# VectorE takes maxima ahead of split remainders, and TensorE adds x2 to the last tile's output

## What was changed

In a q or k projection, VectorE now takes all but the last of the projection's max units ahead of `rest_1`, the last one between `rest_1` and `part_3`, and none behind `part_3`. Before, the first half of them stood between `rest_1` and `part_3`, and the others behind `part_3`. The projections with units are 9 to 19; the q and k ones among them, 11, 13, 14, 17 and 18, have 2, 3, 2, 1 and 3 units.

At the end, TensorE multiplies the second tile's `x2` by the identity into the PSUM banks of the two halves (two banks that the transposes of `x2` used before) behind `experts_down(1)`, and `experts_up` accumulates on top. The first half is copied out and its store issued by ScalarE, the second is copied out by VectorE and stored by SyncE. The first tile is still summed by VectorE.

```diff
 def up_bank(n):
-    return SPARE_BANK if n == len(UPS) - 1 else LATE_BANK + 2 * UPS[n][0]
+    return LATE_BANK if UPS[n][0] == 0 else X2T_BANKS[1][n - 1]
...
-            for n, (i, c0, c1) in enumerate(UPS):
-                sp.wait_ge(s_out, n + 1)
+            for ready, n in ((1, 0), (2, 2)):
+                i, c0, c1 = UPS[n]
+                sp.wait_ge(s_out, ready)
                 sp.dma_start(out[i * P:(i + 1) * P, c0:c1], x2[:, i, c0:c1]).then_inc(s_y, 16)
...
             copy_hwT(1)
+            i, c0, c1 = UPS[1]
+            act.wait_ge(s_up, 2)
+            act.activation(x2[:, i, c0:c1], banks[:, up_bank(1), c0:c1], ACT.Copy).then_inc(s_out_a, 1)
+            act.wait_ge(s_out_a, 1)
+            act.dma_start(out[i * P:(i + 1) * P, c0:c1], x2[:, i, c0:c1]).then_inc(s_y, 16)
...
             for u in range(2, NPROJ):
                 items = AFTER_PROJ[u]
-                half = len(items) // 2
+                for x in items[:-1]:
+                    empty(x)
                 if PROJ[u][0] != "v":
                     rest_1(u)
-                for x in items[:half]:
+                for x in items[-1:]:
                     empty(x)
                 if u == 6:
                     causal_masks()
                 if PROJ[u][0] != "v":
                     part_3(u)
-                for x in items[half:]:
-                    empty(x)
...
             def finish(n):
                 i, c0, c1 = UPS[n]
                 dve.wait_ge(s_up, n + 1)
-                dve.tensor_tensor(out=x2[:, i, c0:c1], in0=banks[:, up_bank(n), c0:c1], in1=x2[:, i, c0:c1],
-                                  op=ALU.add).then_inc(s_out, 1)
+                if i == 0:
+                    dve.tensor_tensor(out=x2[:, i, c0:c1], in0=banks[:, up_bank(n), c0:c1], in1=x2[:, i, c0:c1],
+                                      op=ALU.add).then_inc(s_out, 1)
+                else:
+                    dve.tensor_copy(x2[:, i, c0:c1], banks[:, up_bank(n), c0:c1]).then_inc(s_out, 1)
...
-            for n in range(len(UPS)):
-                finish(n)
+            finish(0)
+            finish(2)
...
-                pe.matmul(banks[:, up_bank(n), c0:c1], hwT[:, i, :], lb_sb[:, c0:c1], start=True, stop=True).then_inc(s_up, 1)
+                pe.matmul(banks[:, up_bank(n), c0:c1], hwT[:, i, :], lb_sb[:, c0:c1], start=(i == 0), stop=True).then_inc(s_up, 1)
+            def carry_over(n):
+                i, c0, c1 = UPS[n]
+                pe.matmul(banks[:, up_bank(n), c0:c1], ident[:, :], x2[:, i, c0:c1], start=True, stop=False)
...
             experts_down(1)
+            for n in range(1, len(UPS)):
+                carry_over(n)
             transpose_gated(1)
             for n in range(1, len(UPS)):
                 experts_up(n)
```

More of the change, by code:

```diff
@@ L349, in block_kernel @@
         s_rt, s_re, s_up, s_out = sem("router_step"), sem("router_exp"), sem("experts_up"), sem("y_ready")
+        s_out_a = sem("y_copied_by_scalar")
         SMALL = 16 * 2
```

## The computation

```python
x = L0_attn_x                                  # (2, 1024, 512)
x = x + attn(layernorm(x))                     # q, k, v with biases, causal softmax, Wo, bo
x = x + ffn(layernorm(x))

# ffn, flat = rows of its input
probs = softmax(flat @ router_w.T + router_b)
topv, topi = top_k(probs, 2)
w = scatter(topi, topv / sum(topv))            # (N, 8)
h = einsum('nd,erd->ner', flat, A)
out = einsum('ner,eor->no', h * w[:, :, None], Bm) * 0.5
```

## Where the time went without the edit

| | us |
|---|---|
| time, median of 3 runs | 165.35 (165.13 to 165.47) |
| profiled execution, its time | 164.24 |
| profiled execution, span of the slowest core | 162.2 |
| PE busy | 142.6 (88%) |
| DVE busy | 110.1 (68%) |
| ACT busy | 79.3 (49%) |
| POOL busy | 45.9 (28%) |

### Profiler output for the unedited kernel

How to read it: one execution, slowest core, us unless ns; L and a number is a source line. 1 busy time by engine, 2 the same in 40 slices (tenths; PEclk the granted TensorE clock), 3 DMA queues, 4 the chain that set the end, 5 groups by cost and what they waited for, 6 DMA issues and landing times.

```text
span 162.2 us, 3550 instructions; the slowest of 8 cores (161.0 to 162.2 us)
## 1 busy us (share of the span) xinstructions
PE 142.6 (88%) x1328; PEld 95.5 (59%) x1328; DVE 110.1 (68%) x295; ACT 79.3 (49%) x152; POOL 45.9 (28%) x110
## 2 busy tenths in 40 slices
PE   0459999999999999995999999999998899999833
PEld 0348777887566765673556554656565676675521
DVE  4779776663996769937999999799972231325452
ACT  3127887843114334123475656584858656673210
POOL 4475936820003200200033222323232630231100
PEclk9999999999999999999999999999999999999985
DMA  7699786548994344436454894000000000000003
GB/s 146 168 324 372 126 245 181 149 132 178 240 232 109 83 124 71 62 46 194 106 161 76 172 236 185 6 2 4 0 4 2 6 0 4 0 4 0 0 7 123
DMA packets 15928, 17.35 MB, mean 107 GB/s; under 512 B 2656, under 2 KB 12384, under 8 KB 15656
## 3 DMA queue, kind: packets, MB, share of 16 engines
q1 hardware_dynamic: 15912, 17.14, 43.0%
HBM read 7.93 MB, written 0.52 MB: 52 GB/s over the span
## 4 chain that ended last, share of the span: by engine, by line
PE 64%; DVE 16%; ACT 9%; DMA 4%; issue 2%; POOL 2%; SPq 1%; DVEq 0%; ACTq 0%
PE banks L960 11%; PE banks L1062 11%; PE banks L1015 9%; PE banks L1047 8%; PE banks L1019 8%; DVE junk L754 6%; PE banks L1070 5%; DMA ks<-in_x 4%; PE banks L1022 4%; DVE mx L757 2%; ACT pt L648 2%; DVE rest L800 2%; PE banks L1108 2%; ACT split L564 2%; PE banks L971 2%
## 5 line engine op out<-in xcount | busy, mean ns | idle before, releaser
L648 ACT ACTIVATE pt<-banks 128x512 f32<-128x512 f32 (+3 forms) x72 | 40.8, 599 | 21.5 <-PE banks L1047 20.7
L754 DVE CUSTOM_DVE_ANT_0 junk<-banks,strip 128x512 bf16<-128x512 f32 x64 | 42.6, 686 | 4.8 <-PE banks L960 4.7
L960 PE MATMUL banks<-ks,qs 96*128 96x512 bf16 x96 | 35.6, 387 | 2.6 <-DVE mx L754 2.4
L523 POOL TENSOR_SCALAR_AFFINE_SELECT pt<-pt 32x128 f32<-32x128 f32 x64 | 19.6, 309 | 58.4 <-ACT pt L648 57.6
L1047 PE MATMUL banks<-qs,ks 106*128 106x128 bf16 (+7 forms) x288 | 27.3, 219 | 1.3 <-ACT pt L648 1.1
L1047 PEld LDWEIGHTS banks<-qs,ks 106*128 106x128 bf16 x288 | 20.5, 98 | 10.6 <-ACT pt L648 2.7
L1062 PE MATMUL banks<-pt,vg 128*32 128x128 f32 (+7 forms) x576 | 23.4, 279 | 0.6 <-POOL pt L523 0.6
L757 DVE TENSOR_REDUCE mx<-banks 128x1 f32<-128x512 f32 x32 | 22.0, 687 | 0.5 <-PE banks L960 0.5
L960 PEld LDWEIGHTS banks<-ks,qs 96*128 96x128 bf16 x96 | 9.1, 97 | 18.5 <-DVE mx L754 10.3
L494 POOL TENSOR_TENSOR w_lo<-ks,w_hi 128x512 fp32r<-128x512 f32 x8 | 10.3, 1283 | 30.0 <-ACT w_hi L548 30.0
L1062 PEld LDWEIGHTS banks<-pt,vg 128*32 128x32 f32 x576 | 12.9, 109 | 6.8 <-issue 2.2
(11 more groups left out here) (95 smaller groups left out, 187.0 us busy)
## 6 DMA issues: line engine op xcount, KB each, us to landing
ks<-split SPq DMA_DIRECT2D x48, 128.0 KB, 3.0
ks<-in_x SPq DMA_DIRECT2D x8, 256.0 KB, 7.3
qs<-split SPq DMA_DIRECT2D x24, 64.0 KB, 2.0
ks<-in_wk SPq DMA_DIRECT2D x4, 256.0 KB, 7.2
ks<-in_wq SPq DMA_DIRECT2D x4, 256.0 KB, 6.3
ks<-in_wv SPq DMA_DIRECT2D x1, 1024.0 KB, 9.5
wo_sb<-in_wo SPq DMA_DIRECT2D x1, 1024.0 KB, 10.6
ks<-k_rows SPq DMA_DIRECT2D x4, 160.0 KB
```

The costliest lines, as they stand in the source:

```text
L523: pool.affine_select(out=blk, in_=blk, compare_op=ALU.is_ge, fill=0.0, base=0, pattern=[[0, HG], [1, OWN]], channel_multiplier=-1).then_in ...
L648: act.activation(dst, src, ACT.Exp, scale=Q_SCALE).then_inc(s_exp, 1)
L754: dve.tensor_tensor_reduce(junk[:, AT[x] % RING, :], ring_bank(x), strip[:, :], 1.0, LOW, ALU.add, ALU.max, dst).then_inc(s_emptied, 1)
L960: pe.matmul(bank, qs[0:TERMS, t, j, i * P:(i + 1) * P], ks(t)[0:TERMS, j, c * CH:(c + 1) * CH], start=True, stop=True).then_inc(s_filled, 1)
```

## Measured

The edit saved 2.5% of the run time.

| | before | after |
|---|---|---|
| time, median | 165.38 us | 161.03 us (160.90 to 161.63) |
| profiled execution, its time | 164.24 | 160.97 |
| span of its slowest core | 162.2 | 159.0 |

The ratio is 0.9747 (0.972 to 0.9774): 4.35 us faster by the medians, 4.2 by the ratio, where 2.15 were forecast. Executions in which a whole die ran at a lower clock are left out of every figure of this document, since they occur in either kernel.

The account below looks back on a forecast made before the run. The ring of three banks was taken to bound TensorE in the late projections, with both engines full afterwards. 165.35 - 1.2 (earlier start) - 0.9 (clock in the tail) = 163.25 us; predicted 163.2 us, range 162.3 to 164.5.

Parts of the forecast that it names:

- Where TensorE waited, and that its wait goes: In projection 19 TensorE waits 1.23 and 0.54 us for a bank; it loses most of this 1.77 us.
- How much is passed on: From projection 18 on, an earlier start passes on only as far as the later of VectorE and TensorE: 1.2 us.
- The sum itself: Whole kernel: 165.35 us less 1.2 and 0.9 us gives 163.25 us.
- The tail: At the end, identity matmuls probably keep TensorE's clock up, 0.9 us counted; copies and ScalarE's help save about nothing.
- The forecast's slower case: Clock still falls; late remainders and third parts hold a projection's bank on one core: 165.85 us; slower given 0.04.

## Review

### Why the prediction was too small

**The main cause.** The new order of VectorE's reads makes the kernel faster, and it does so twice. Alone, with the end of the kernel left as it was, it took the kernel from 165.3 to 161.65 us (ratio 0.9786, 3.5 us of the 4.2 to 4.35). About 2.2 us are work that starts earlier on every core: the stretch from the first v projection to the first scores takes 42.3 us instead of 44.9, and 0.4 us are given back later. The other 1.3 us come from the slowest core: the time is that of the slowest of eight, and with the new order two disturbances of single cores, told below, are gone or rare.

**Where TensorE waited, and that its wait goes: right.** The forecast was that TensorE loses most of its 1.77 us of waiting in projection 19; 0.28 us were left, and that projection became 1.65 us shorter.

**How much is passed on: the mechanism right, the size wrong.** The forecast said that the later of the two engines decides, VectorE, and counted only its two reads in projection 18, 1.2 us. With the new order in projection 18 alone the stretch to the first scores was 1.63 us shorter and 0.4 were given back, so 1.2 passed on, as forecast. But the new order in projections 11, 13 and 14 brought another 1.0 us. TensorE's waits there, 0.2 to 0.5 us each in projections 12, 14 and 16, hardly show as idle time, since a matmul's modelled end overlaps the next one's start; they show when one compares the times at which the projections end. This term was 2.2 us, not 1.2.

**The sum itself: the step that failed most.** It took 165.35 us, the median, and subtracted what the trace of one core in one execution showed. But that execution took 164.24 us, 1.1 us less than the median, and none of its cores showed what usually sets the time: the forecast put nothing down for a disturbance of the slowest core, and about 1.3 us of the gain lie there. In 45 of 48 executions of the kernel before at least one core had a mean clock under 0.9815, and in 40 of them such a core was the slowest. Behind TensorE's waits of 1.23 and 0.54 us in projection 19 the clock goes to the 1.2 GHz level on such a core, and 1.6 us more are lost (seen in the traces of three cores). With these waits filled by unused matmuls, and just as long, 0 of 80 cores had such a clock; with the new order 0 of 64 (four executions each of the order alone and of the whole change). The second disturbance is a wait of TensorE for its own instructions, 0.3 to 1.6 us at the 21st score step, on 12 of 40 cores with the old order and 1 of 24 with the new. The late weights are issued 9.0 us after the first exponential in the kernel before and 10.8 to 11.5 after the change, so a piece of program fetched about 12 us after it meets fewer of them. Filling TensorE's waits alone, which removes the first disturbance, took the kernel to 164.69 us, 0.45 us faster and not clear of noise, as the second remained. With the waits filled, two unused matmuls at the end and the late weights held back until the 13th exponential it took 163.55 us, 1.6 us faster (1.1 to 2.2), without any work starting earlier.

**The tail: the mechanism right, its worth counted on the wrong core.** The forecast was 0.9 us from a clock that stays up, and nothing from copies instead of adds and from the second engine. In the profile experts up takes 1.13 us instead of 2.07. Two identity matmuls whose result nobody uses gave the same time as the real tail change (165.01 and 164.95 us, 0.4 us faster), so no share of the copies or of the second engine can be measured beside the clock. But alone it brought 0.4 and not 0.9, since the slowest core was often one that lost its time elsewhere. Also, the profiled execution of the kernel before, with 2.07 us on seven of eight cores, was not typical. In the profiles, cores with a mean clock of 0.986 or less and no fall in mid-kernel ran experts up in 2.0 to 2.1 us, those above it in at most 1.9. Over all executions of the kernel before only 143 of the 277 cores without the fall in mid-kernel are that low; with the identity matmuls it is 3 of 125, and with the new order alone 10 of 32. On top of the order the tail brought about 0.6 us (161.65 to 161.03), with intervals that overlap.

**The sum by measurement.** 2.2 us of earlier work and 1.6 of disturbances and clock make 3.8 of the 4.2 by the ratio. The rest lies within the intervals, and no run settles it. That the later weights are what saves TensorE's program load in the changed kernel is argued from their times and from the kernels that held them back; it was not tried in the changed kernel itself. The share of the two disturbances in its gain is carried over in the same way, from kernels with the old order.

**The forecast's slower case** (remainders and third parts come too late) did not occur: VectorE's extra reads lie in time in which it was idle, and its idle time ahead of the remainder is still 0.94 us.

### What to carry to other kernels

On several cores the time is that of the slowest, and one profile shows one draw of it: compare the profiled execution's time with the median first, and the cores' spans and clocks over several runs, before you sum rows of one core. A short wait of TensorE can cost twice, as itself and by the clock behind it, and only on some cores. When two independent disturbances each set the slowest core in turn, removing one shows little; test them together.

### What the runs showed of the hardware

- TensorE's clock fell behind waits of only 1.23 and 0.54 us, at full work before them, and on about a quarter of the cores (107 of 384 by their mean clock; 3 cores seen in traces), with the same program and the same waits on all. The Trainium skill, TensorE: Matmul & The Clock Gate, section Part 1: The HAM clock gate, says that the activity monitor grants one of two levels, half or full; the trace agrees, with 0.50 and 1.00 in every stretch that holds no change of it.
- TensorE's program comes in pieces of 16,384 bytes, one every 6 to 9 us in the later score steps. Amid 2.3 MB of weight loads a piece came up to about 7 us later than without them (9.9 to 19.5 us after the first exponential, 11.7 to 13.6 with the weights held back), and TensorE stood up to 1.6 us. The profile names such a wait only "issue".
- Nine extra matmuls placed in waits (seven of 512 columns, two of 256) cost no measurable time and gained some.
